# No zero matmuls ahead of TensorE's waits in a four-layer diffusion transformer on eight cores

### What does this kernel compute?

```python
def _L0(x, c, context, ...):            # 512 queries, 512 keys
    x = x + gate_a * (softmax(q @ k.T * scale) @ v) @ W_proj      # self attention
    x = x + cross_attention(_ln(x), _ln(context))                 # 77 keys
    x = x + gate_m * gelu(modulate(_ln(x)) @ W_mlp1) @ W_mlp2
    return x
def _L1(x, mod, context, ...):
    x = x + windowed_attention(x) * g_msa                         # windows of 64, shifted by 32
    x = x + topk_cross_attention(x, context) * g_mca              # softmax over the top 16 of 77 scores
    x = x + swiglu(x) * g_mlp
    return x
def _L2(x, cond, context, mask, ...):   # rotary embedding, masked self attention, cross attention, MLP
def _L3(x, x_kv, t, ...):               # cross attention, projection
x = _L3(_L2(_L1(_L0(x))))
```

### What does the change do?

The most that `FILL` can hold is set to zero, so `keep_warm` issues nothing for any piece. The operand of zeros is still set, and the orders, the banks and all waits stay as they are.

```diff
@@ -403,7 +403,7 @@
 FILLER = 0.0135
 
 FILL_PART = 0.5
-FILL_MOST = 160
+FILL_MOST = 0
 
 LAG = 2
 SKEW = 2
```

### Where does the old version spend its time?

One profiled execution on the slowest core, in us unless ns is written; L12 is line 12 of the kernel. 1 busy time (PEld: TensorE's weight loads), 2 busy tenths in 40 slices (PEclk: granted clock), 3 DMA queues, 4 the chain that ended last, 5 costly groups with the idle time before them and its releaser, 6 DMA issues.

```text
span 363.1 us, 7954 instructions; the slowest of 8 cores (357.4 to 363.1 us)
## 1 busy us (share of the span) xinstructions
PE 296.4 (82%) x2856; PEld 187.0 (52%) x2856; DVE 220.0 (61%) x860; ACT 190.9 (53%) x535; POOL 99.0 (27%) x145
## 2 busy tenths in 40 slices
PE   0395197999999999999999987856998299888786
PEld 0274042435445676887877644443676055544443
DVE  7634189959652466543586789999566446523232
ACT  3130001675788799599785745765343046517343
POOL 4753137001010111420122446357384300000110
PEclk9995588999999999999895999998799769999999
DMA  7448980000000000000000000000010200000000
GB/s 201 176 60 109 195 340 21 2 3 3 1 2 2 4 3 2 0 3 2 2 5 1 3 2 1 2 2 2 22 25 0 66 0 2 2 0 4 0 0 9
DMA packets 7513, 11.58 MB, mean 32 GB/s; under 512 B 3797, under 2 KB 6050, under 8 KB 7090
## 3 DMA queue, kind: packets, MB, share of 16 engines
q1 hardware_dynamic: 6360, 7.85, 9.6%
q10 hardware_dynamic: 522, 2.46, 1.9%
q0 software_dynamic: 592, 0.76, 1.1%
HBM read 8.40 MB, written 0.07 MB: 23 GB/s over the span
## 4 chain that ended last, share of the span: by engine, by line
PE 51%; DVE 24%; ACT 9%; DMA 5%; issue 5%; SPq 3%; POOL 2%; ACTq 0%; DVEq 0%; POOLq 0%
PE bank L1321 11%; PE outputs L1583 5%; PE bank L1539 5%; PE bank L1450 5%; DMA QS<-parts 4%; PE bank L1411 3%; PE bank L1343 3%; DVE left L1083 3%; DVE left L1261 3%; ACT PQ L1014 2%; PE bank L1502 2%; PE bank L1436 2%; PE bank L1488 2%; DVE top L1255 2%; SPq L723 2%
## 5 line engine op out<-in xcount | busy, mean ns | idle before, releaser
L825 POOL TENSOR_TENSOR rstd<-veps,half_neg 128x1 f32<-128x1 f32 x31 | 17.5, 565 | 168.6 <-DVE veps L1067 166.7
L1343 PE MATMUL bank<-idle 128*128 128x512 bf16 (+12 forms) x225 | 59.3, 343 | 3.3 <-DVE mmax L1236 1.7
L1236 DVE TENSOR_REDUCE mmax<-bank 128x1 f32<-128x512 f32 x64 | 40.5, 684 | 18.6 <-PE bank L1411 18.2
L1243 DVE TENSOR_REDUCE shift<-bank 128x4 f32<-128x308 f32 (+2 forms) x56 | 28.6, 519 | 34.6 <-PE bank L1450 17.3
L937 ACT ACTIVATE PT<-bank 128x512 f32<-128x512 f32 x64 | 36.8, 599 | 17.9 <-PE bank L1539 16.4
L1014 ACT ACTIVATE PQ<-bank,shift 128x77 f32<-128x77 f32 (+2 forms) x96 | 30.1, 395 | 26.3 <-DVE shift L1243 23.3
L1014 ACT ACTIVATE PQ_others<-bank,shift 128x77 f32<-128x77 f32 (+1 forms) x144 | 33.5, 336 | 7.8 <-DVE shift L1264 5.7
L1343 PEld LDWEIGHTS bank<-idle 128*128 128x128 bf16 x225 | 22.5, 104 | 26.2 <-DVE mmax L1236 7.3
L939 ACT ACTIVATE PT<-bank 77x512 f32<-77x512 f32 (+2 forms) x44 | 26.1, 593 | 18.6 <-PE bank L1321 18.5
L1411 PE MATMUL bank<-KS,QS 96*128 96x512 bf16 x64 | 23.7, 413 | 9.7 <-DMA QS<-parts 9.7
L1164 DVE COPY PT<-bank 77x512 f32<-77x512 f32 (+2 forms) x28 | 19.1, 684 | 16.9 <-PE bank L1321 16.5
(11 more groups left out here) (148 smaller groups left out, 559.9 us busy)
## 6 DMA issues: line engine op xcount, KB each, us to landing
W<-in_w SPq DMA_DIRECT2D x1, 1920.0 KB, 22.9
ada_then_heads<-in_ada ACTq DMA_DIRECT2D x1, 1408.0 KB, 9.4
Wg<-in_raw SPq DMA_DIRECT2D x1, 1088.0 KB, 16.5
rows<-in_row SPq DMA_DIRECT2D x1, 896.0 KB, 13.8
QS<-parts SPq DMA_DIRECT2D x12, 64.0 KB
context_then_hidden<-in_wc ACTq DMA_DIRECT2D x1, 512.0 KB, 10.3
rope<-in_rope SPq DMA_DIRECT2D x1, 512.0 KB, 17.4
KS<-parts SPq DMA_DIRECT2D x16, 32.0 KB, 2.1
```

The costliest lines, as they stand in the source:

```text
L1236: dve.tensor_reduce(mmax[:, b, t, h:h + 1], src[:, :], AX, ALU.max).then_inc(empty, 1)
L1243: dve.tensor_reduce(shift[:, b, n % PQ_SLOTS[b], 0:CB[s]], src[:, 0:CB[s] * KEYS[s]].rearrange("p (i k) -> p i k", i=CB[s]), AX, ALU.min)\
L1343: pe.matmul(to[:, 0:n], idle[:, 0:P], idle[:, 0:n], start=True, stop=True)
```

### How fast was the old version?

| | before |
|---|---|
| median of 3 runs (lowest to highest) | 365.01 us (364.31 to 368.63) |
| span of the profiled execution, slowest of 8 cores (core 2) | 363.1 us |
| spans of the 8 cores | 357.4 to 363.1 us |
| mean granted TensorE clock, die 0 / die 1 | 0.929 / 0.934 |
| busy: PE / DVE / ACT / POOL | 82% / 61% / 53% / 27% |
| matmuls on PE | 2856 |

### What happened to the run time?

Change in run time: +5.7%.

| | before | after |
|---|---|---|
| median of 5 runs (lowest to highest) | 365.01 us (364.31 to 368.63) | 387.57 us (384.96 to 387.87) |
| ratio after / before, 95% interval | | 1.0571 (1.0509 to 1.0634) |
| span of the profiled execution, slowest core | 363.1 us (core 2) | 382.3 us (core 0) |
| mean granted clock, die 0 / die 1 | 0.929 / 0.934 | 0.808 / 0.811 |
| busy PE | 82% | 75% |

The account below looks back on a forecast made before the run. TensorE was taken to bound most of the kernel, with 51% of the chain of waits. Zeros leaving the chain and a lower clock after 210 us gave 365.0 - 11.6 + 21 = 374 us, range 358 to 390 us.

Parts of the forecast that it names:

- Step 1: Whole kernel: TensorE has 51% of the chain of waits; removing the zeros takes at most 11.6 us off it.
- Step 2: Before 210 us: TensorE is full with real work, so little else than the zeros' gain can happen there.
- Step 3: From 210 us on: clock at its lower level, 1.2 of 2.4 GHz, for about 40% more of it, adding 21 us.
- the forecast's price: Eight matmuls of L1502: 2.01 us at the lower clock against 1.17 us at the higher, +72%.
- The opposite case: After 210 us: remaining real work holds the clock, kernel gets faster to 353.4 us; chance of faster by over 2% 0.17.

### Why the kernel got slower, and where the prediction was wrong

**The outcome and its cause.** Without the matmuls of zeros the kernel takes 387.57 us instead of 365.01 us, ratio 1.0571 (1.0509 to 1.0634). The cause is TensorE's granted clock. Its mean fell from 0.93 to 0.81, and two stretches account for nearly all of the loss: about 11 us between 54 and 96 us, in the scores and value sums of the first self attention, and about 11 us after 321 us, in the last two cross attentions and the MLP between them. With only the zeros of the first stage put back (32 of 225 matmuls) the kernel took 376.77 us, with only those of the last two cross-attention stages (60) 377.74 us, with both 366.41 us, beside 365.31 us for the kernel before. By the ratios that is 2.6% and 2.3% regained alone and 5.4% together. That it is the clock and not the occupied engine was shown by giving every zero matmul one row in place of 128: the same count, columns and places, and the kernel took 413.08 us, with the clock at 0.77 to 0.79 and TensorE busy at 0.50 for whole stretches. What the clock costs in the first stage shows within one execution of the kernel with the late zeros alone: the four cores at 0.50 to 0.54 from 60 to 96 us took 372 to 375 us, the four at 0.81 to 0.86 took 362 to 366 us.

**Step 1, TensorE bounds most of the kernel and at most 11.6 us of zeros lie on the chain of waits.** This holds as a bound. PE still has 48% of the chain. The zeros of the first stage were 12.2% of the chain between 54 and 96 us, 5.1 us, and none of it was seen as a gain, because the real work at half clock took more. The rest of them was 3.4 us between 96 and 210 us and 3.2 us after that. In the middle, 4 us of delay came back between the window stage's first projections and the end of the masked scores. That is not all from zeros gone: the kernel before had a spell at clock 0.50 from 192 to 201 us, where the kernel after was at 1.00 (core 2 of both).

**Step 2, "Before 210 us little else can happen, because TensorE is full there with real work".** This is the step that failed: the sum put nothing down for the part before 210 us but the zeros gained. TensorE was indeed full from 60 to 96 us, 34.85 of 36 us, and it stayed full at a clock of 0.51, with 241 matmuls where there had been 415. That was worth 11 us, half of the whole loss. A full engine has next to no idle time to absorb the longer matmuls, so a low clock there goes into the time. The step also took a busy engine as one whose clock is safe. It was not: in the first stage there are thin places until about 66 us, where scores wait for maxima and exponentials. The clock fell in one of them, and afterwards the real mix (96-row scores, and value sums that write 9 columns of the array) ran at 0.50 for some 30 us on six of the eight cores before the clock rose; two cores got it back earlier, with a mean of 0.70 and 0.83 from 60 to 96 us.

**Step 3, the clock goes low for about 40% more of the part after 210 us, at 21 us.** The mechanism was right, and the size and the place were not. In the kernel after, the clock from 210 us on was 0.76 against 0.94, which is 0.36 more of it at the lower level, close to the 40%. But it cost 11 us and not 21. The term took TensorE's 51% of the whole kernel's chain of waits for this last part, 78 us. Added up piece by piece, the chain of the kernel before gives TensorE 58 of the 153 us after 210 us (38%) and VectorE 61 us, and 3 of TensorE's 58 us are zeros. With 55 us in place of 72, at 40% more of the lower clock and +72% for a matmul there, the same sum gives 55 x 0.4 x 0.72 = 16 us. The rest of the miss is in the place. From 210 to 321 us, where VectorE has 53 us of the chain and TensorE 39 us, the clock was 0.83 against 0.92 and the delay stayed at 7 us. With the zeros between the first stage and the last two cross attentions left out and all others kept, the kernel was 0.3% slower than before (1.0002 to 1.0063). So nearly all of the price fell after 321 us. There the clock was 0.64 against 1.00, TensorE's part of the chain grew from about 18 to 28 us, and eight matmuls of the last MLP took 2.06 us instead of 1.17 us, +76% beside the +72% of the forecast's price. How a lower clock and fewer zeros on the chain balance in the middle was not taken apart.

**The sum.** The forecast was 365.0 - 11.6 + 21 = 374 us, and 387.6 us was measured. The direction was right and the time lies inside the range of 358 to 390 us, but the change is +22.6 us (5.7% or 21 us by the ratio) where +9.4 us was forecast. The missing term is the first stage, +11 us net, of which nothing stood in the sum. In the rest the credit of 11.6 us and the price of 21 us were both too large, and that their difference, 9.4 us, came near the 11 us that was lost after 321 us is luck. The opposite case, that the real work alone holds the clock and the kernel gets faster, to 353.4 us, did not occur: no core of the kernel after had a mean clock above 0.85, and none of its spans was under 370 us.

**What the zeros do in the first stage, and what stays open.** A narrower theory was tried, that the clock falls once before 60 us and that real work would hold it if it did not. It is wrong. With only the 17 zero matmuls before the first exponential the kernel took 387.76 us, as without any. The clock was at 1.00 up to about 60 to 63 us on some cores and then fell. With only the 15 later ones it took 380.94 us: the clock had fallen at 54 us and came back at 71 us instead of 95 us. Both groups together give 376.77 us. They do not keep the clock up throughout either: in the kernel before it fell on four of eight cores between 54 and 66 us and was back at 1.00 within 3 to 7 us, where the kernel after stayed at 0.50 for some 30 us on six. So what the zeros of the first stage are seen to do is to end a low stretch soon, and on the other cores none began. Which property of a matmul keeps the clock was tried only in the one pair of 1 and 128 rows. Whether rows, columns written or data type make the real mix of the first stage weak was not tried.

The Trainium skill ("TensorE: Matmul & The Clock Gate", section "Part 1: The HAM clock gate") says that the array is throttled by default and that activity releases the throttle, with two levels, 1.2 and 2.4 GHz. The traces agree on the levels: the low stretches stand at 0.50 of 2.4 GHz and the high ones at 1.00, with values between only where a stretch holds both, and the eight matmuls went from 1.17 to 2.06 us. The same section says that the clock follows how busy TensorE has been recently. With busy in the profile's sense the runs do not agree: with one-row zeros the engine was busy 6.00 of 6 us at 0.50, in stretch after stretch from 354 to 402 us on the slowest core.

### What carries over to other kernels?

Before matmuls of zeros are taken out, or put in, look at each stage by its granted clock and not by TensorE's busy share. A stage that is busy all through can lose as much as any other when the clock falls: here 11 us in 42. A stage where another engine holds more of the chain can lose next to nothing: here about 1 us at a clock of 0.80. Count what a low clock costs from TensorE's part of the chain in that stage, not in the whole kernel. Put the zeros where a thin place stands ahead of a full stage, and at the end of the kernel, where TensorE had 46% of the chain: here, with 92 of the 225 matmuls, the kernel was within 0.3% of its time with all. Give them all 128 rows: of the two forms tried, one row made the kernel slower than no zeros at all.

### What did the runs show of the hardware?

- TensorE at half clock can stay there while it is busy nearly without a gap: in the kernel with only the first 17 zeros, 0.50 from 63 to 93 us with 29.3 of 30 us busy (core 0), and 6.00 of 6 us at 0.50 near the end of the kernel with one-row zeros.
- Matmuls of zeros over 128 rows hold the clock up or bring it back, those over one row with the same columns do not: mean clock 0.93 against 0.77 to 0.79, 365.31 against 413.08 us.
- A low stretch can end early: in the kernel before, on core 2, the clock was 0.63 from 57 to 60 us, 0.80 from 60 to 63 us and 1.00 from there; in the kernel after it was 0.50 from 60 to 93 us.
- The granted clock of the same program differs from core to core in one execution: in the kernel after, from 60 to 96 us, it was 0.50 on cores 0 and 1 and 0.83 on core 4, and core 4 was done at 371.1 us while core 0 took 382.3 us. The time is the slowest core's, and in this execution cores with more of the low clock took longer.
